# Heads 0 and 1 projected together, and the value products in another order, at the start of an attention kernel

**Profile.** The page is one execution under the profiler, slowest core; times in us unless marked ns, Lnnn a source line. Parts: engine busy times, 40 slices in busy tenths (PEclk is TensorE's granted clock), DMA queues, the critical chain, the costliest instruction groups (busy, mean ns, idle before and its releaser), DMA issues.

```text
span 519.0 us, 7594 instructions; the slowest of 8 cores (513.6 to 519.0 us)
## 1 busy us (share of the span) xinstructions
PE 503.3 (97%) x2322; PEld 416.2 (80%) x2322; DVE 430.9 (83%) x579; ACT 374.1 (72%) x702; POOL 372.4 (72%) x294
## 2 busy tenths in 40 slices
PE   7999997999999999899999999999999999999997
PEld 5687776888888878788888888888888888787775
DVE  2648984988889999989889988889898898999834
ACT  4527874777778889778778767687776877888830
POOL 4827783778766899798666776677676786799840
PEclk9999997999999999999999999999999999999999
DMA  8957680504123072605245252524215251632114
GB/s 222 247 132 173 202 183 12 123 22 111 35 69 73 14 188 77 161 16 123 61 118 138 86 156 88 132 84 114 71 30 127 81 119 56 162 104 62 60 54 173
DMA packets 34984, 55.23 MB, mean 106 GB/s; under 512 B 15232, under 2 KB 17280, under 8 KB 34688
## 3 DMA queue, kind: packets, MB, share of 16 engines
q1 hardware_dynamic: 34944, 54.75, 40.8%
HBM read 21.11 MB, written 8.59 MB: 57 GB/s over the span
## 4 chain that ended last, share of the span: by engine, by line
PE 84%; ACT 3%; DMA 3%; DVE 3%; issue 3%; POOL 2%; SPq 1%; DVEq 0%; ACTq 0%; POOLq 0%
PE ps_g L518 19%; PE ps_o L565 10%; PE s L545 10%; PE ps_o L567 10%; PE st_all L647 10%; PE st_all L649 10%; PE ps_g L534 7%; POOL p_hl L1108 2%; DMA ring_all<-x_in 2%; DMA k<-qk_l 2%; PE st_all L551 1%; PE st_all L552 1%; PE st_all L518 1%; ACT p_hl L841 1%; PE s L518 1%
## 5 line engine op out<-in xcount | busy, mean ns | idle before, releaser
L1108 POOL TENSOR_TENSOR p_hl<-p,p_hl 128x512 fp32r<-128x512 f32 x256 | 326.6, 1299 | 117.5 <-ACT p_hl L841 117.3
L838 ACT ACTIVATE p<-st_all 128x512 f32<-128x512 f32 x256 | 154.1, 602 | 88.6 <-PE st_all L649 75.5
L927 DVE TENSOR_REDUCE nm<-s 128x1 fp32r<-128x1024 f32 x125 | 152.3, 1218 | 36.5 <-PE s L545 33.7
L924 DVE TENSOR_TENSOR acc<-acc,p 128x512 f32<-128x512 f32 x224 | 155.0, 692 | 9.3 <-ACT p_hl L841 1.9
L841 ACT ACTIVATE p_hl<-st_all 128x512 fp32r<-128x512 f32 x256 | 155.0, 605 | 0.0
L647 PE MATMUL st_all<-q,k 128*128 128x512 f32 x256 | 100.7, 393 | 3.6 <-issue 3.6
L565 PE MATMUL ps_o<-p_hl,v_hl 128*128 128x512 f32 x256 | 101.4, 396 | 0.9 <-POOL p_hl L1108 0.7
L567 PE MATMUL ps_o<-p_hl,v_hl 128*128 128x512 f32 x256 | 101.0, 394 | 0.0
L649 PE MATMUL st_all<-q,k 128*128 128x512 f32 x256 | 100.8, 394 | 0.0
L545 PE MATMUL s<-k,q 128*128 128x512 f32 x246 | 80.0, 406 | 2.3 <-DVE nm L927 1.9
L545 PEld LDWEIGHTS s<-k,q 128*128 128x128 f32 x246 | 66.8, 311 | 9.0 <-DVE nm L927 3.4
(11 more groups left out here) (154 smaller groups left out, 654.8 us busy)
## 6 DMA issues: line engine op xcount, KB each, us to landing
k<-qk_h SPq DMA_DIRECT2D x32, 256.0 KB, 4.3
ring_all<-x_in SPq DMA_DIRECT2D x16, 256.0 KB, 3.8
q<-qk_h SPq DMA_DIRECT2D x16, 256.0 KB, 3.8
q<-qk_l SPq DMA_DIRECT2D x16, 256.0 KB, 4.9
k<-qk_l SPq DMA_DIRECT2D x16, 256.0 KB, 5.1
rinv<-rinv_d SPq DMA_DIRECT2D x32, 128.0 KB, 2.8
q<-q SPq DMA_DIRECT2D x31, 128.0 KB, 4.6
wq_pair<-wq_d SPq DMA_DIRECT2D x6, 512.0 KB, 4.2
```

The lines of the kernel that those rows point to most:

```text
L838: nc.scalar.activation(p[:, to, :], st[slot % RING][:], ACT.Exp, scale=SCALE)
L924: nc.vector.tensor_tensor(acc[:], acc[:], probs, ALU.add).then_inc(acc_done, 1)
L927: nc.vector.tensor_reduce(nm[:, it:it + 1], bank, AXX, ALU.max, negate=True).then_inc(max_done, 1)
L1108: nc.gpsimd.tensor_tensor(p_l[:, to, :], p[:, to, :], p_h[:, to, :].bitcast(f32), ALU.subtract).then_inc(pl_done, 1)
```

**Old kernel.**

| what | value |
|---|---|
| median of 3 runs | 528.38 us (528.21 to 543.85) |
| profiled execution | 520.94 us |
| its span, core 1, the slowest | 519.0 us (cores: 513.6 to 519.0) |
| TensorE (PE) busy | 503.3 us, 97% |
| VectorE (DVE) busy | 430.9 us, 83% |
| ScalarE (ACT) busy | 374.1 us, 72% |
| GpSimd (POOL) busy | 372.4 us, 72% |
| mean granted clock of core 1 | 0.993 |

**Computes.**

```python
xr = x.reshape(B, C, S).transpose(0, 2, 1)              # C = 512, S = 1024
qkv = (xr @ w_qkv + b_qkv).reshape(B, S, N_HEADS, 3 * d_k)
q, k, v = jnp.split(qkv, 3, axis=-1)
attn = jnp.einsum('bihd,bjhd->bijh', q, k) * scale
attn = jax.nn.softmax(attn, axis=2)
out = jnp.einsum('bijh,bjhd->bihd', attn, v).reshape(B, S, N_HEADS * d_k)
out = out @ w_proj + b_proj
return out.transpose(0, 2, 1).reshape(B, C, H, W) + x
```

**Modification.**

- The projections of heads 0 and 1 go over the same block of x before the next block; head 1 had followed as two separate groups of 12.
- The 18 warm-up matmuls take 512 columns in place of 128, and their moving operand is set by a memset first.
- The value pairs use two banks in place of three. Pairs 0 and 1 stand around early score tiles 2 and 3, pairs 2 and 3 ahead of the wait for the moves, and each waits for the low parts of the pair two before it. ScalarE and VectorE evict in the new order; maxima 4 and 5 stand behind all value pairs.
- The first bias load brings 2 of 8 columns; the others are loaded in unit 1 of the body.
- The low part of the last block's second half is made by VectorE in place of GpSimd.

```diff
--- before.py
+++ after.py
@@ -206,7 +206,7 @@
         ps_g = ctx.enter_context(nc.psum_tensor("ps_g", [P, HALF], f32))
 
         qk_banks = [ps_o, acc, ps_g, st[2]]
-        v_banks = [ps_o, acc, ps_g, ps_o]
+        v_banks = [ps_o, acc, ps_o, acc]
         s1_banks = [s1[:], st_all[:, 0:S]]
         out_banks = [s1[:, cols(0)], s1[:, cols(1)], ps_g[:], st[1][:], st[2][:], ps_o[:], acc[:], st[0][:]]
         res_last = ring + [t[:] for t in stage] + [p[:, i, :] for i in range(2)]
@@ -227,6 +227,7 @@
         ones_set = sem("ones_set")
         wp_high = sem("wp_high")
         x_low_first = [sem(f"x_low_first{n}") for n in range(NH)]
+        x_low_end = sem("x_low_end")
         k_copied = sem("k_copied")
         q_copied = sem("q_copied")
         ready = sem("ready")
@@ -373,7 +374,7 @@
                 for k in range(ks.start, ks.stop):
                     load_x_first(k)
             bq = b_qkv.rearrange("(h c) -> c h", c=3 * D)
-            sp.dma_start(bqk[:], bq[0:P, :], allow_slow_non_contiguous=True).then_inc(bqk_loaded, 16)
+            sp.dma_start(bqk[:, 0:2], bq[0:P, 0:2], allow_slow_non_contiguous=True).then_inc(bqk_loaded, 16)
             for j in (1, 2):
                 load_w(j, ALL_K, w_loaded[j])
 
@@ -413,6 +414,8 @@
                         sp.wait_ge(wqk_stored[head // 2], 16)
                         load_wq(head)
                     if U == 1 and B.first:
+                        sp.dma_start(bqk[:, 2:HEADS], bq[0:P, 2:HEADS], allow_slow_non_contiguous=True
+                                     ).then_inc(bqk_loaded, 16)
                         bvv = b_qkv.rearrange("(k a c) -> a c k", a=2, c=3 * D)
                         for a in range(2):
                             sp.dma_start(bv[a * D:(a + 1) * D, :], bvv[a, 2 * D:3 * D, :],
@@ -580,13 +583,15 @@
 
             pe.wait_ge(ones_set, 1)
             for _ in range(WARM_UP):
-                nc.tensor.matmul(ps_g[:, 0:P], ones[:], ones[:], start=True, stop=True)
+                nc.tensor.matmul(ps_g[:], ones[:], acc_h[:], start=True, stop=True)
             for k in range(KT):
                 for n in range(NH):
                     for e in range(k * NT // KT, (k + 1) * NT // KT):
                         _, i, j = TERMS[e]
                         if i:
                             pe.wait_ge(wqk_low[0], k // HALF_K + 1)
+                        elif j and k == KT - 1 and n == 1:
+                            pe.wait_ge(x_low_end, 1)
                         elif j:
                             pe.wait_ge(x_low_first[n], k + 1)
                         else:
@@ -595,32 +600,32 @@
                         mm = project_qk(qk_banks[n], 0, 0, n, (e,))
                     if k == KT - 1:
                         mm.then_inc(qk_done, 1)
-
-            project_qk(qk_banks[2], 0, 1, 0, range(NT)).then_inc(qk_done, 1)
+                for n in range(NH):
+                    mm = project_qk(qk_banks[2 + n], 0, 1, n, range(k * NT // KT, (k + 1) * NT // KT))
+                    if k == KT - 1:
+                        mm.then_inc(qk_done, 1)
+
             pe.wait_ge(k_copied, 1)
             pe.wait_ge(q_copied, 1)
             pe.wait_ge(h_done, NH)
             early_scores(0)
             early_scores(1)
-            project_qk(qk_banks[3], 0, 1, 1, range(NT)).then_inc(qk_done, 1)
+            for j in range(2):
+                pe.wait_ge(wv_low[j], 1)
+            pe.wait_ge(l_done, 1)
+            first_v(0)
             for it in range(2, EARLY):
                 pe.wait_ge(max_done, it - 1)
                 early_scores(it)
-
-            for j in range(2):
-                pe.wait_ge(wv_low[j], 1)
-            for pair in range(2):
-                pe.wait_ge(l_done, pair + 1)
+            pe.wait_ge(l_done, 2)
+            first_v(1)
+            for pair in range(2, V0):
+                pe.wait_ge(vl_done, pair - 1)
                 first_v(pair)
             pe.wait_ge(moved[0], 16 * MOVES)
             for it in range(EARLY, MAX0):
                 pe.wait_ge(max_done, it - 1)
                 first_scores(0, it, s1_banks[it % 2]).then_inc(s1_done, 1)
-                if it == EARLY:
-                    pe.wait_ge(l_done, 3)
-                else:
-                    pe.wait_ge(vl_done, 1)
-                first_v(it - 2)
 
             pe.wait_ge(l_done, QK0)
             pe.wait_ge(max_done, MAX0)
@@ -810,12 +815,13 @@
                 w_high_qk(j, ALL_K)
                 w_high_v(j)
 
-            act.wait_ge(moved[0], 16 * MOVES)
-            act.wait_ge(s1_done, EARLY)
-            for n in range(NH):
-                act.wait_ge(qk_done, n + 3)
-                qk_high(1, n, qk_banks[n + 2])
             for i in range(V0):
+                if i == V0 - 1:
+                    act.wait_ge(moved[0], 16 * MOVES)
+                    act.wait_ge(s1_done, EARLY)
+                    for n in range(NH):
+                        act.wait_ge(qk_done, n + 3)
+                        qk_high(1, n, qk_banks[n + 2])
                 act.wait_ge(v_done, i + 1)
                 v_high(i, v_banks[i])
 
@@ -842,6 +848,8 @@
                     kind, i, e, span = B.group(U)
                     if kind == "qk" and e == span - 1:
                         head, n = divmod(i, 2)
+                        if B.first and i == 4:
+                            act.wait_ge(bqk_loaded, 32)
                         act.wait_ge(qk_done, at(16, i + 1))
                         if n == 0:
                             act.wait_ge(moved[(head - 1) % 2],
@@ -950,7 +958,8 @@
                 nc.vector.tensor_tensor(low, raw, high.bitcast(f32), ALU.subtract).then_inc(wv_low[j], 1)
 
 
-            nc.vector.memset(ones[:].bitcast(f32), 1.0).then_inc(ones_set, 1)
+            nc.vector.memset(ones[:].bitcast(f32), 1.0)
+            nc.vector.memset(acc_h[:].bitcast(f32), 1.0).then_inc(ones_set, 1)
             for i, ks in enumerate(K_HALVES):
                 high, low, raw = qk_part(0, ks)
                 dve.wait_ge(wqk_high[0], i + 1)
@@ -959,6 +968,10 @@
                     dve.wait_ge(x_high, 2 * k + 1)
                     nc.vector.tensor_tensor(xs[1][:, k, cols(0)], x_stage[k], xs[0][:, k, cols(0)].bitcast(f32),
                                             ALU.subtract).then_inc(x_low_first[0], 1)
+            k = KT - 1
+            dve.wait_ge(x_high, 2 * k + 2)
+            nc.vector.tensor_tensor(xs[1][:, k, cols(1)], x_stage[k + KT], xs[0][:, k, cols(1)].bitcast(f32),
+                                    ALU.subtract).then_inc(x_low_end, 1)
             dve.wait_ge(bqk_loaded, 16)
 
             dve.wait_ge(h_done, 1)
@@ -967,18 +980,23 @@
             dve.wait_ge(h_done, NH)
             for n in range(NH):
                 qk_low(0, n, qk_banks[n])
-            for it in range(EARLY):
+            for it in range(2):
                 dve.wait_ge(s1_done, it + 1)
                 maximum(it, s1_banks[it % 2])
-            for n in range(NH):
-                dve.wait_ge(h_done, n + 3)
-                qk_low(1, n, qk_banks[n + 2])
             for i in range(V0):
+                if i == V0 - 1:
+                    for n in range(NH):
+                        dve.wait_ge(h_done, n + 3)
+                        qk_low(1, n, qk_banks[n + 2])
                 dve.wait_ge(vh_done, i + 1)
                 v_low(i, v_banks[i])
-                if EARLY + i < MAX0:
-                    dve.wait_ge(s1_done, EARLY + i + 1)
-                    maximum(EARLY + i, s1_banks[i % 2])
+                if i == 0:
+                    for it in range(2, EARLY):
+                        dve.wait_ge(s1_done, it + 1)
+                        maximum(it, s1_banks[it % 2])
+            for it in range(EARLY, MAX0):
+                dve.wait_ge(s1_done, it + 1)
+                maximum(it, s1_banks[it % 2])
             dve.wait_ge(vl_done, V0)
 
             def body(B):
@@ -1081,7 +1099,7 @@
             nc.gpsimd.memset(q2[0:D, :].bitcast(f32), 0.0)
             for i in range(2):
                 nc.gpsimd.memset(k2[i][0:D, :].bitcast(f32), 0.0)
-            for k in range(KT):
+            for k in range(KT - 1):
                 pool.wait_ge(x_high, 2 * k + 2)
                 nc.gpsimd.tensor_tensor(xs[1][:, k, cols(1)], x_stage[k + KT], xs[0][:, k, cols(1)].bitcast(f32),
                                         ALU.subtract).then_inc(x_low_first[1], 1)
```

**Outcome.** The edit cost 2.7% of the run time.

| kernel | median | ratio to the kernel before, 95% interval |
|---|---|---|
| before | 528.3 us, 6 runs | |
| changed | 540.55 us (536.34 to 542.55), 6 runs | 1.027 [1.0225, 1.0315] |
| changed, a second time, beside the partial kernels | 539.52 us (538.41 to 542.41), 4 runs; before 524.47 us | 1.030 [1.0255, 1.0345] |

A forecast was written before the change was run, and what follows sets the result against it. The prediction took the chain before the body as the bound, with TensorE gapless behind it: body start at 37.0 us against 38.5 gives 1.4 to 1.7 us, so 528.4 - 1.5 = 526.9 us, range 525.3 to 528.9.

The forecast's parts named there:

- a start with fewer idle gaps: Before the body: what the start gains passes to the end nearly whole, 1.4 to 1.7 us, as TensorE is then gapless.
- matmuls shown at 0.63 us: Head 0's projection at 9.27 us: the longer warm-up brings the short form, 0.40 us, from the start.
- head 1's matmuls 0.23 us apart: First three blocks: 18 matmuls ahead of head 0's last block take 4.1 us, which waits for x had left partly free.
- The body's start: After the last early maximum: the body can start at 37.0 us, against 38.5 us before.
- value pair 2: Value products ahead of the body: pair 2 runs from 27.2 us and pair 3 to 33.2 us.
- Head 0's low parts: End of head 0's projection: about 1.4 us later, low parts near 21.1 us instead of 19.7.
- DVE's last stretch: Just before the body: low parts of pair 3 to 34.5 us, then two maxima of 1.23 us, to 37.0 us.
- The wait for the moves: Ahead of the last value groups: the moves still land at 30.6 us, but the two groups behind no longer wait.
- The strongest counter-case: Maxima 2 and 3, behind the first pair's low parts, stored near 31 us, loaded near 38.5; kernel 529.5 us; no separate chance.
- The last weights: Weights of the last pair on ScalarE: it comes free of them about 1 us earlier than at 26.6 us.
- The prediction's 26.6 us: Time before the change at which ScalarE was taken to come free of the weights of the last pair.

The follow-up runs named there:

- the partial kernels: The kernel before with the long warm-up and interleaved projection alone (539.52 us, 1.0281), and with the new order of value products, evictions and maxima alone (531.97 us, 1.0127).

**Why the prediction was wrong.**

The prediction said 526.9 us, 1.5 us less than before; the kernel took 540.55.

**The main cause, absent from the prediction: on some or all cores the granted clock of TensorE falls to 0.81 at about 17 us into the kernel and stays there for some 160 us.** The long warm-up together with the projection of both heads without pauses brings it. Put into the kernel before, these two alone took 539.52 us, 1.0281 times the time before, with every core's mean clock at 0.94. The long warm-up alone took 0.9989 times, and the change with the projection back in its old order 1.0055 times, with no core below 0.988 in ten executions. In the profile of the change the four cores with the cut have spans that average 11.5 us more than those of the four without.

The step that failed is the one that took a start with fewer idle gaps for a plain gain, passed to the end nearly whole. It said that matmuls shown at 0.63 us would show 0.40, and that head 1's matmuls 0.23 us apart would fill waits for x that had left TensorE partly free. Both are what the trace shows, from 9 us to 17 us. But the sum put the change of the clock behind the start at nothing, without a reason, and the prediction gave a loss of over 2% a chance of 0.01.

What it is in the two parts together that brings the cut is not shown. With the long warm-up and the waits for x in place, 8 of 10 executions stayed whole, and 10 of 10 in the change with the old projection order; so filling the waits matters. But the change with the short warm-up ran its projection without a pause from 11.84 to 20.95 us at the full clock and held a clock of 1.00 there, and 5 of its 10 executions stayed whole. In the profile of the change itself, core 3 ran the same unbroken projection as core 7 and kept 1.00.

The Trainium skill, TensorE: Matmul & The Clock Gate, in Part 1: The HAM clock gate, tells of a peak-current limiter that takes a whole die to 13/16 of the clock once three of its cores run dense matmuls and holds it while the load lasts, and says that all-ones operands don't trip it. The level agrees: 13/16 is 0.81, the granted clock of these rows. The ones operands are no counter-evidence: the warm-up multiplies ones, and alone it left 8 of 10 executions whole, as 21 of 25 of the kernel before were. In three things the traces differ, and they decide. The kernel before, with TensorE 97% busy on its slowest core, kept all eight cores at 0.993 or above in its profile. In the change cores 0 and 1 were cut while 2 and 3 of the same die kept 0.995 and 1.000. And the cut ended after some 160 us although TensorE stayed busy, 20 of 20 us from 160 to 180 us. That the limiter of the page is what acted here is a likely reading and not shown; the trace shows the granted clock and not what set it.

**The body's start.** The prediction put it at 37.0 us against 38.5 on the slowest core before. It came at 40.14 us on the slowest core, and at 38.17 to 38.73 us on the four cores with the full clock; in the kernel before it came at 36.66 to 38.57 us, by core. So the forecast gain of 1.5 us isn't there on uncut cores either. The term that was mis-sized is TensorE's own queue ahead of value pair 2. The prediction let that pair start at 27.2 us, when the low parts of pair 0 would be ready, and on the slowest core they were ready at 27.11 us. But TensorE had pair 0, two score tiles and pair 1 to do first, 7.7 us in a row from 22.28 us on. Head 0's low parts, put at 21.1 us, ended at 22.0 us on the slowest core. Pair 0 then waited for GpSimd's low part of the second pair of value weights (from 20.89 us, 1.29 us long), which stands behind ScalarE's evictions of head 0, and began at 22.28 us (on core 3 at 22.04 us, behind a pause of 0.56 us). Pair 2 began at 30.0 us on the slowest core and at 29.0 us on core 3. DVE's last stretch, the low parts of pair 3 and two maxima of 1.2 us, had been counted rightly (33.2 to 37.0 us, 3.8 us; on the slowest core 36.42 to 40.04 us, 3.6 us), but at the end of a schedule that ran ahead of the real one. With the value order alone in the kernel before, the time was 1.0127 times that of before, from three executions without a cut: it is a loss in itself, not a gain. Part of that stands at the new pause ahead of the body: on five of the eight cores the granted clock fell to 0.50 there for about 3 to 6 us, which it did on none in the kernel before.

**What held, and what only seemed to.** The wait for the moves left the chain. The strongest counter-case named a late store of the maxima as the danger; the store was issued at 29.40 us and the load at 30.85 us, and the body waited until 40.14 us for the last maximum, so the load is not what held it up. The last weights were forecast about 1 us earlier through the shorter bias load. ScalarE's step on them began at 23.01 us on core 1 in place of 25.03. But that gain isn't shown to come from the bias load: over the cores the step began at 22.60 to 23.43 us in the change (22.00 to 25.03 before), with ScalarE busy on earlier steps and no wait for the weights ahead of it, and the kernel before with only the long warm-up and the interleaved projection, and the old bias load, shows 22.61 to 23.38 us. The prediction's 26.6 us is the end of the step behind the one at 25.03 us, which itself ends at 26.09 us.

**What stays open.** The change and the two parts alone take the same 539.52 us (1.030 and 1.0281, each within 0.005), so no added loss of the value order can be seen beside the cut; why was not tried. Nor was it tried why TensorE pauses more often ahead of score matmuls later in the body in kernels with the new value order (5.2 to 12.7 us a core without the cut, 1.2 to 5.0 us in the kernels with neither). The change with the old projection order loses 0.55% where the value order alone loses 1.27%; the two were measured on different chips, their intervals overlap, and which of the other parts, the shorter bias load, the long warm-up or the low part on VectorE, gives something back was not separated.

**What to carry to other kernels.**

Before filling the last idle gaps of TensorE at the start of a kernel that runs on all cores, read the granted clock of every core, not only that of the slowest one, and run the change several times: here a longer warm-up and a projection without pauses, harmless or uncertain one by one, together cost the clock of the next 160 us in every execution. A stretch with TensorE busy for 60 of 60 us is not proof of full speed; compare the number of matmuls in it. And moving work ahead of a wait pays only if what is moved behind it, here two maxima, is not what the next stage waits for.

**What the runs showed of the hardware.**

- The granted clock has a level of 0.81 beside 1.00, with matmuls of 512 columns 0.26 us apart in place of 0.23. In the profiles of the change and of the two parts alone it began between 16 and 18 us and ended between 175 and 180 us while TensorE stayed busy.
- Cores fell in neighbouring pairs (0 and 1, 2 and 3, 4 and 5, 6 and 7), in every execution with a cut of every kernel here: one pair alone up to all four. In the profile of the change they were 0 and 1, 6 and 7.
- Late in a pause of 2.67 us of TensorE, or right behind it, the granted clock fell to 0.50 for about 3 to 6 us on five of eight cores (value order alone, 39 to 46 us).
- A cut to 0.81 for 160 us did not cost 19% of them. In the profile of the change a cut core started 743 matmuls in the first 180 us and a whole one 798, and their spans were 11.5 us apart, all on average.
- It is a matter of how often. Executions with cores below 0.95: 4 of 25 before on one chip and none of 7 on another, 1 of 4 with the value order alone, 2 of 10 with the long warm-up alone, 5 of 10 with the interleaved projection and the short warm-up, 0 of 10 with the long warm-up and the old order, and all 14 with both parts.
- After 18 warm-up matmuls of 512 columns the projection's matmuls start 0.23 us apart from 9 us on, where none waits; after 18 of 128 columns they start 0.42 to 0.44 us apart until about 11.5 us.
